# Where a two-block transformer kernel does its last attention rows, its first feed-forward load and its first half batch

**Profiler page.** One profiled execution on the slowest core, in us unless ns is written; L12 is line 12 of the kernel. 1 busy time (PEld: TensorE's weight loads), 2 busy tenths in 40 slices (PEclk: granted clock), 3 DMA queues, 4 the chain that ended last, 5 costly groups with the idle time before them and its releaser, 6 DMA issues. The chain is left out here.

```text
span 593.7 us, 14336 instructions
## 1 busy us (share of the span) xinstructions
PE 525.4 (88%) x5104; PEld 446.1 (75%) x5104; DVE 447.6 (75%) x1056; ACT 371.5 (63%) x588; POOL 294.1 (50%) x269
## 2 busy tenths in 40 slices
PE   2596998989898988989395889999999999999997
PEld 2375776868677776867284669989999999999997
DVE  2728798988888897976393788888878788878862
ACT  2224787776777685876223766666667666776750
POOL 0500524645444454373145456656666666666642
PEclk9978899999999999999879699999999999999999
DMA  9702038351708071232404211122221122222112
GB/s 223 184 17 67 18 109 281 89 158 40 181 3 216 3 196 28 73 81 72 116 1 125 81 45 59 63 76 79 79 79 61 63 79 79 79 79 79 36 35 72
DMA packets 52192, 52.07 MB, mean 88 GB/s; under 512 B 3608, under 2 KB 51376, under 8 KB 52152
## 3 DMA queue, kind: packets, MB, share of 16 engines
q1 hardware_dynamic: 49800, 50.06, 29.3%
q10 hardware_dynamic: 2352, 1.47, 1.1%
HBM read 34.72 MB, written 16.79 MB: 87 GB/s over the span
## 5 line engine op out<-in xcount | busy, mean ns | idle before, releaser
L1669 PE MATMUL bank<-signs,act_hi 128*128 128x256 f32 x512 | 124.0, 281 | 0.5 <-DVE act_lo L1764 0.4
L1669 PE MATMUL bank<-signs,act_lo 128*128 128x256 f32 x512 | 123.9, 281 | 0.0
L1708 ACT ACTIVATE bank<-bank,ffn_small 128x512 f32<-128x512 f32 x128 | 94.9, 752 | 38.9 <-PE bank L1657 38.9
L1764 DVE TENSOR_TENSOR act_lo<-bank,act_hi 128x512 fp32r<-128x512 f32 x128 | 86.8, 690 | 24.0 <-ACT bank L1708 21.7
L1669 PEld LDWEIGHTS bank<-signs,act_hi 128*128 128x128 f32 x512 | 96.4, 188 | 3.8 <-DVE act_lo L1764 1.2
L1669 PEld LDWEIGHTS bank<-signs,act_lo 128*128 128x128 f32 x512 | 96.4, 188 | 2.6
L1706 ACT ACTIVATE act_hi<-bank,ffn_small 128x512 fp32r<-128x512 f32 x64 | 50.0, 782 | 33.6 <-PE bank L1657 33.6
L1829 POOL TENSOR_TENSOR y<-y,y_tmp 128x256 f32<-128x256 f32 x64 | 47.3, 740 | 33.3 <-DVE y_tmp L1773 33.3
L1762 DVE CAST act_hi<-bank 128x512 fp32r<-128x512 f32 x64 | 43.8, 684 | 24.7 <-ACT bank L1708 24.7
L1657 PE MATMUL bank<-h_hi,signs 128*128 128x512 f32 x128 | 54.6, 426 | 4.3 <-PEq L171 4.3
L916 ACT COPY prob_t<-bank 128x512 f32<-128x512 f32 x64 | 34.5, 591 | 35.4 <-PE bank L543 35.4
(11 more groups left out here) (186 smaller groups left out, 1266.4 us busy)
## 6 DMA issues: line engine op xcount, KB each, us to landing
x_pair<-x_between SPq DMA_DIRECT2D x16, 512.0 KB, 3.9
out<-y SPq DMA_DIRECT2D x15, 512.0 KB, 2.9
x_pair<-in_x SPq DMA_DIRECT2D x24, 256.0 KB, 4.0
x_win<-in_x SPq DMA_DIRECT2D x16, 256.0 KB, 4.2
x_between<-x_win SPq DMA_DIRECT2D x16, 256.0 KB
x_rest<-in_x SPq DMA_DIRECT2D x8, 256.0 KB
x_between<-x_rest SPq DMA_DIRECT2D x8, 256.0 KB
f_gate_now<-gates_between SPq DMA_DIRECT2D x16, 128.0 KB, 3.7
```

Of the source, the lines that this page charges most:

```text
L1669: done = nc.tensor.matmul(result[t % 2][:, 0:E], a[:, par, f, t * P:(t + 1) * P], w2_sign[:, f, :], start=f == 0 and a is act_hi, stop=f = ...
L1708: nc.scalar.activation(bank, bank, ACT.Gelu, scale=alpha1[:, f:f + 1], bias=bias1[:, f:f + 1]).then_inc(gelu_done, 1)
L1764: nc.vector.tensor_tensor(act_lo[:, par, f, :], bank, act_hi[:, par, f, :].bitcast(F32), ALU.subtract).then_inc(act_lo_ready, 1)
```

**Starting point.**

- median of three runs: 589.21 us (589.14 to 594.13)
- the profiled execution's own time: 595.77 us
- its span: 593.7 us
- TensorE matmul busy: 525.4 us (88%)
- VectorE busy: 447.6 us (75%)
- ScalarE busy: 371.5 us (63%)
- GpSimd busy: 294.1 us (50%)
- load of a unit's rows (x_pair<-x_between, 512 KB), issue to landing: 3.9 us (median)

**Task.**

```python
sa, ca, ga, sb, cb, gb = silu(c) @ wmod            # per batch, gates kept away from 0
h = layernorm(x) * (1 + ca) + sa
q, k, v = h @ Wq + bq, h @ Wk + bk, h @ Wv + bv    # 16 heads of 16
# row 0 attends to all rows; the other rows, from row 1 on:
# windows of 64 rows, one in every 128, attend inside themselves; rows between windows get zeros
out = concat([gctx, local], axis=1) @ Wo + bo
x = x + ga * out
h = layernorm(x) * (1 + cb) + sb
h = gelu(h @ binarize(w1).T + b1)                  # 1024 hidden
x = x + gb * (h @ binarize(w2).T + b2)
```

**Modification.** The first block no longer projects, gates and adds the last batch's attended rows; the feed-forward does it between the steps of its first unit, and SyncE stores them there (`attended_out`, `gate_attended`, `add_attended`). The tiles that this needs are kept for both blocks (`LastRows`). The load of the first unit's rows is issued in iteration NB - 2 instead of NB - 1. In the prologue, batch 0's first half is normalised, turned and projected before its second half; the weights of keys and queries have a semaphore of their own, and the value weights are split later; the max hops of batch 0's row 0 move into iteration 0 and the first scores are shifted in the prologue. Row 0's last steps stand a little earlier in the ninth iteration.

```diff
-RING_FIRST = ("X00", "X01", "X10", "X11", "K0", "Q0", "K1", "Q1", "G")
+RING_FIRST = ("X00", "X01", "K0", "Q0", "K1", "Q1", "X10", "X11", "G")
...
 # SyncE, first block
-                if isinstance(b, int) and b == NB - 1:
+                if isinstance(b, int) and b == NB - 2:
                     load_unit(0)
...
-                if known_from(b, 1):
+                if known_from(b, 1) and known_below(b, NB):
                     store_win(b - 1, 1 - par)
...
 # TensorE, iteration
                 if cur:
                     project_v(b, 0)
+                if isinstance(b, int) and b == 0:
+                    global_hop(0)
+                if cur:
                     project_v(b, 1)
+                if isinstance(b, int) and b == 0:
+                    global_hop_back(0)
+                if cur:
                     scores(b, 1)
-                if prev:
-                    turn_inverse(b - 1, 1)
                 if isinstance(b, int) and b == NB:
                     global_out()
                 if prev:
+                    turn_inverse(b - 1, 1)
...
+                if isinstance(b, int) and b == 0:
+
+                    pe.wait_ge(gates_ready, 1)
...
-                if prev:
+                if prev and cur:
                     window_out(b - 1, 1 - par, 0)
...
 # TensorE, prologue
-            turn_x(0, 0, 1, 0)
-            turn_x(0, 0, 1, 1)
-            global_tokens()
             pe.wait_ge(weights_ready, 1)
             project(0, "K0", WK, 0)
             project(0, "Q0", WQ, 0)
+            global_tokens()
+            project(0, "K1", WK, 1)
             global_queries()
-            pe.wait_ge(setup_loaded, 16 * 7)
-            pe.wait_ge(masks_ready, 1)
+            scores(0, 0)
+            project(0, "Q1", WQ, 1)
+            pe.wait_ge(masks_ready, 2)
             global_directions()
             value_bias_out()
-            scores(0, 0)
-            project(0, "K1", WK, 1)
-            project(0, "Q1", WQ, 1)
+            turn_x(0, 0, 1, 0)
+            turn_x(0, 0, 1, 1)
+            pe.wait_ge(weights_ready, 2)
+            taken("X10", 0)
+            taken("X11", 0)
+            global_scores(0, 0)
             modulations(((SB, 3), (CB, 4)), mod_rest_loaded, mod_rest_full)
             gate_products()
-            global_scores(0, 0)
-            global_hop(0)
-            global_hop_back(0)
...
 # VectorE, prologue
-            statistics(0, 1)
-            normalise(0, 0, 0)
-            global_statistics()
-            normalise(0, 0, 1)
+            statistics(0, 0)
+            low_parts(WK, w_k)
+            normalise(0, 0, 0)
+            low_parts(WQ, w_q[:]).then_inc(weights_ready, 1)
+            dve.wait_ge(small_loaded, 16 * 3)
+            dve.wait_ge(ident_loaded, 16)
...
+            low_first_h(0)
+            low_first_h(1)
+            global_statistics()
+            statistics(0, 1)
             normalise_tokens()
...
+            shift_scores(0, 0)
...
 # SyncE, feed-forward
-            sp.wait_ge(x1_stored, 16 * X1_STORES * NB)
+            last_win = list(attended(x1[NB - 1], last_rows.x_win[:, last_par, :, :]))
+            sp.wait_ge(x1_stored, 16 * (X1_STORES * NB - len(last_win)))
...
+                if isinstance(v, int) and v == 0:
+                    sp.wait_ge(last_rows.win_added, 2 * NB)
+                    for dram, tile in last_win:
+                        sp.dma_start(dram, tile).then_inc(x1_stored, 16)
...
 # TensorE, feed-forward
+            def attended_out(two):
+
+                for p in (2 * two, 2 * two + 1):
+                    for c in range(EC):
+                        done = nc.tensor.matmul(result[two][:, (p % 2) * E:(p % 2 + 1) * E],
+                                                last_rows.ctx_full[:, last_par, c, p * P:(p + 1) * P],
+                                                last_rows.w_o[:, c, :], start=c == 0, stop=c == EC - 1)
+                done.then_inc(rows_full, 1)
...
                     if cur:
                         up(v, par, f)
+                    if isinstance(v, int) and v == 0 and f < 2:
+                        attended_out(f)
...
 # VectorE, feed-forward
+            def gate_attended(two):
+
+                dve.wait_ge(rows_full, two + 1)
+                gate = last_rows.gate_now[:, last_par, :].unsqueeze(1).broadcast_to([P, 2, E])
+                nc.vector.tensor_tensor(last_rows.attn_tmp[:, two, :].rearrange("p (t e) -> p t e", e=E),
+                                        result[two][:].rearrange("p (t e) -> p t e", e=E), gate,
+                                        ALU.mult).then_inc(rows_gated, 1)
...
                         low_activation(v, par, f)
+                    if isinstance(v, int) and v == 0 and 1 <= f <= 2:
+                        gate_attended(f - 1)
...
 # GpSimd, feed-forward
+                    if isinstance(v, int) and v == 0 and 1 <= f <= 2:
+                        add_attended(f - 1)
```

More of the change, by code:

```diff
@@ L27 @@
 EPS = 1e-5
-DVE_BEFORE, DVE_FIRST, DVE_STEPS = 19, 12, 12
+DVE_BEFORE, DVE_FIRST, DVE_STEPS = 20, 11, 12
 F_BEFORE, F_STEPS = 2, 6
@@ L72, in ring_uses @@
         return list(RING_FIRST)
-    uses = [n for n in RING if 0 <= it + RING_LAG.get(n, 1) < NB]
+    uses = [n for n in RING if 0 <= it + RING_LAG.get(n, 1) < NB and not (it == NB and n in ("W0", "W1"))]
     return uses + RING_LAST if it == NB - 1 else uses
@@ L108, in adaln_block @@
         first = FirstUnit(sb, sem)
+        last_rows = LastRows(sb, sem)
         signs = sb("signs", [P, 2 * FC * E], F32R)
@@ L114, in adaln_block @@
         psum = [ctx.enter_context(nc.psum_tensor(f"bank{i}", [P, 512], F32)) for i in range(8)]
-        phase_a(nc, psum, ident, modt, neg_half, x_pair, h_full, h_hi, h_lo, first, ffn, x1_stored, x_in_loaded,
+        phase_a(nc, psum, ident, modt, neg_half, x_pair, h_full, h_hi, h_lo, first, last_rows, ffn, x1_stored, x_in_loaded,
                 x, wq, bq, wk, bk, wv, bv, wo, bo, w1, w1t, b1, w2t, b2, ct, wmod, wkt, ident_in, hmask_in, gates, x1)
-        phase_b(nc, psum, ident, modt, neg_half, x_pair, h_full, h_hi, h_lo, first, ffn, x1_stored, x_in_loaded, gates, x1, out)
+        phase_b(nc, psum, ident, modt, neg_half, x_pair, h_full, h_hi, h_lo, first, last_rows, ffn, x1_stored, x_in_loaded, gates, x1, out)
 class FfnWeights:
@@ L155, in __init__, with attended @@
         self.h_new = h_full[:, 1, :].rearrange("p (c n) -> p c n", c=EC)
+class LastRows:
+    def __init__(self, sb, sem):
+        self.w_o = sb("w_o", [P, EC, E])
+        self.ctx_full = sb("ctx_full", [P, 2, EC, HALF])
+        self.attn_tmp = sb("attn_tmp", [P, 2, 512])
+        self.gate_now = sb("gate_now", [P, 2, E])
+        self.x_win = sb("x_win", [P, 2, 4, E])
+        self.win_added = sem("win_added")
+def attended(batch, tile):
+    view = batch.rearrange("(p r) e -> r p e", r=256)
+    yield view[1:65, :, :], tile[0:64, 0:4, :]
+    yield view[129:193, :, :], tile[64:128, 0:4, :]
 def ffn_units(dram):
@@ L166, in unit_at, with phase_a @@
     return v + 1 - 2 * par
-def phase_a(nc, psum, ident, modt, neg_half, x_pair, h_full, h_hi, h_lo, first, ffn, x1_stored, x_in_loaded,
+def phase_a(nc, psum, ident, modt, neg_half, x_pair, h_full, h_hi, h_lo, first, last_rows, ffn, x1_stored, x_in_loaded,
             x, wq, bq, wk, bk, wv, bv, wo, bo, w1, w1t, b1, w2t, b2, ct, wmod, wkt, ident_in, hmask_in, gates, x1):
@@ L176, in sem @@
             return ctx.enter_context(nc.semaphore(name))
-        WQ, WK, WV = range(3)
+        WK, WQ, WV = range(3)
         w_q = sb("w_q", [P, EC, E])
@@ L181, in phase_a @@
         w_kt = sb("w_kt", [P, EC, E])
-        w_o = sb("w_o", [P, EC, E])
+        w_o, ctx_full, attn_tmp = last_rows.w_o, last_rows.ctx_full, last_rows.attn_tmp
+        gate_now, x_win, win_added = last_rows.gate_now, last_rows.x_win, last_rows.win_added
         w_hi = sb("w_hi", [P, 3, EC, E], F32R)
@@ L199, in phase_a @@
         x_ln = x_pair
-        x_win = sb("x_win", [P, 2, 4, E])
         x_rest = sb("x_rest", [P, 4, E])
@@ L217, in phase_a @@
         inv_t = sb("inv_t", [P, HALF])
-        ctx_full = sb("ctx_full", [P, 2, EC, HALF])
-        attn_tmp = sb("attn_tmp", [P, 2, 512])
-        gate_now = sb("gate_now", [P, 2, E])
         gated_bias = sb("gated_bias", [P, 2, E])
@@ L279, in phase_a @@
         mod_rest_loaded = sem("mod_rest_loaded")
-        qkv_loaded = sem("qkv_loaded")
+        qk_loaded = sem("qk_loaded")
+        small_loaded = sem("small_loaded")
         ident_loaded = sem("ident_loaded")
@@ L326, in phase_a @@
         win_biased = sem("win_biased")
-        win_added = sem("win_added")
         g_var_ready = sem("g_var_ready")
@@ L351, in transfers @@
             if half == 0:
-                yield view[1:65, :, :], tile[0:64, 0:4, :]
-                yield view[129:193, :, :], tile[64:128, 0:4, :]
+                yield from attended(batch, tile)
             else:
@@ L737, in iteration @@
                     project_v(b, 0)
```

(103 more changed lines are left out.)

**Forecast.** The prediction took VectorE to bound the kernel in the last batch. It summed 9 us there, 2.5 at the block boundary and 5 in the prologue to 16.5 us, giving 572.7 us, range 566 to 580.

**After the run.** Run time went down by 2.9%.

The changed kernel took 574.6 us (median of four executions, 573.42 to 575.79) beside 591.67 us of the kernel before: a ratio of 0.9705, 95% interval 0.9635 to 0.9776. The profiled execution took 574.81 us, its span is 572.7 us.

The account below looks back on a forecast made before the run.

Parts of the forecast that it names:

- The early load: Last batch: the first unit's rows, loaded one batch earlier, lie ready, so VectorE's whole wait goes; about 9 us.
- The passage between the blocks: Block boundary: the feed-forward opens near 320, but VectorE first waits there for unit 1's load; 2.5 us gained.
- The prologue: Before the batch loop: projections start some 8 us sooner, the rest still follows at the slow matmul rate; 5 us kept.
- A rival: Old prologue with idle matmuls: the faster rate is the gain, kernel 7 us or more faster, 585 us or less; no chance given.
- The way to a slower kernel: Prologue: VectorE stands behind weights and small loads, 8 us; moved work delays the feed-forward 4 us more: 592 us; slower 0.02.

**Why the prediction was right in its sum and off in its terms.**

The forecast was 572.7 us (16.5 us off the 589.21 us then known of the kernel before) and the measured time 574.6 us, inside its range of 566 to 580. It was a sum of three terms, 9 + 2.5 + 5 = 16.5 us. Undone one at a time, the three parts are worth 7.7, 1.6 and 7.5 us, together 16.8 us, beside the 17.1 us between the medians (591.67 and 574.6). Two terms were too high, by 1.3 and 0.9 us, and one too low by 2.5, a third of its true size. That the sum came out so close is luck: the errors cancel.

**The main cause is two parts of equal size.** With the old prologue alone put back the kernel took 582.1 us, with the first unit's load alone put back 582.33 us, against 574.6 us. Either undone costs 7.5 to 7.7 us by the medians (7.6 and 6.6 by the ratios to the kernel before).

**The early load: said 9 us, worth 7.7.** The forecast was that VectorE's whole wait of 8.87 us in the last batch goes. The wait did go, and with it TensorE's idle time of 9.73 us behind it (0.77 is left) and ScalarE's of 9.98 (0.55 is left). What was missed is the return: VectorE now reaches the first unit's normalisation sooner in GpSimd's addition to the rows between windows, and takes 2.86 us for it instead of 1.67. With the load put back, the statistics were 9.15 us later, and the work behind the normalisation 7.95 us.

**The passage between the blocks: said 2.5 us, worth 1.6 by the medians.** With the last rows put back into the first block, and row 0's last steps in their old order, the kernel took 576.16 us. The mechanism held: the block opened earlier (303.5 us against 308.1 with the last rows put back), but VectorE's idle time ahead of the second unit's rows was then 6.76 us, 3.0 of it behind the opening, since their load is issued only at 302.68, when row 0's store has landed. The size is not settled: 1.6 us by the medians, 0.4 by the ratios to the kernel before that was timed beside each, and 2.4 in the traces, where the turning of the second unit's rows comes 2.8 us later with the last rows put back and 0.4 of that is there ahead of the passage. That the wait hides the moved matmuls is right as well, but only just, for they take 3.34 + 1.89 us in the feed-forward where the forecast had 3.69: with the second unit's rows loaded early VectorE started 3.8 us sooner and the kernel gained only 1.1 us by the medians. In that trace TensorE, with eight of the moved matmuls at the slower of its two matmul rates (3.62 us, where the other eight take 1.89), is the last to arrive.

**The prologue: said 5 us, worth 7.5.** This is the term that was mis-sized. The forecast let the projections start some 8 us sooner and then took 3 of these back, since the rest of the prologue still follows "before the loop, at the same slow matmul rate, with VectorE's gates now on its path". The first half was right: the first projection starts at 17.74 us, against 26.40 in the kernel before and 26.18 with the old prologue alone put back. Most of that is VectorE, which in the kernel before stands for the second half's rows before it normalises the first half:

```profile
16.11 1.41 DVE L1056 BATCH_NORM_STATS2 stats<-x_pair 128x6 f32<-128x256 f32 x4 [5.86 <-DMA x_pair<-in_x]
...
18.05 1.37 DVE L1076 TENSOR_SCALAR x_n<-x_pair,mean_var,rstd 128x256 f32<-128x256 f32 x4
```

In the changed kernel it normalises the first half 7.0 us sooner:

```profile
11.03 1.38 DVE L1111 TENSOR_SCALAR x_n<-x_pair,mean_var,rstd 128x256 f32<-128x256 f32 x4 [0.92 <-POOL rstd L1471]
```

The step that failed is the second: nothing was taken back before the loop. The lead over the kernel with the old prologue put back was 8.4 us at the first projection and 10.4 at the loop's first value matmul (36.91 against 47.29). Two things were missed there. The maximum over row 0's scores moved into the loop: with the old prologue TensorE waits 2.42 and 0.77 us for its two steps right ahead of the loop, in the changed kernel they stand between the value projections, without a wait:

```profile
38.53 0.38 PE L620 MATMUL bank<-ident,g_max 128*1 128x128 f32 x2
...
40.45 0.38 PE L625 MATMUL bank<-ones,g_top 1*128 1x1 f32 x2
```

And the slow rate did not hold: from 21.7 us on the matmuls ran at the faster rate, and the first scores took 1.10 us where the trace of before has 1.98. (With the old prologue put back the rate rose too, at 29.4 us, so the rate is not what sets these two apart.)

What is given back is given back in the first iteration: against the old prologue put back, TensorE's second, third and fourth scores of the first batch come 11.95, 8.15 and 6.71 us sooner, and the third scores of the last batch 6.67. In this iteration of the changed kernel TensorE stands 3.4 us ahead of the third scores, until VectorE has shifted the second by their maximum, as its waits show (engine, what it would write, what it waited for: us in total, times, longest):

```profile
PE bank L548 <- DVE prob L1066: 3.4, 1, 3.4
```

VectorE has the gates, batch 1's statistics and its normalisation ahead of that shift, and TensorE's matmuls behind the wait are at the slower rate again (1.92 us for scores that take 1.10). With the old prologue put back no wait of TensorE in the first iteration is longer than 1.0 us. So VectorE's gates do cost, as forecast, but in the loop, and out of a lead that had grown.

**Order more than rate.** A rival was that the new prologue gains because TensorE is kept busy and so runs faster. Idle matmuls put into the old prologue did raise the rate there (0.23 us from start to start from 26 us on, where the trace of before has 0.43), and the kernel took 0.9975 of its time, interval 0.9938 to 1.0013: at most 3.7 us less. Its loop still began 8.7 us later than with the new order (45.65 against 36.91). So the larger part of the gain comes from what waits for what: the first projection needs only half the rows and two of the three weights, the maximum over row 0's scores no longer holds the loop's start, and the first scores are shifted before the loop. What each of these is worth by itself was not measured.

**The way to a slower kernel did not come.** It was that VectorE would stand in the new prologue behind weights and small loads, and that the moved work would delay the feed-forward. The three small loads that VectorE needs first (the head mask and the biases of queries and keys) were on the chip 6.8 to 7.1 us after their issue, where before they took 12.2 to 12.5; they are now issued ahead of three large weights, and the bias of the values, still issued behind these, took 13.7. None of VectorE's waits in the new prologue was longer than 2.63 us. And with the last rows put back the second unit's rows are turned later, not sooner.

**What to carry to other kernels.**

A load that an engine first uses in a stage bound by that engine is to be issued as soon as its tile is free, ahead of that stage's own loads: here one line was worth 7.7 us. Work moved behind a barrier is free only as long as the engine that takes it waits for something else there; when that wait is later taken away, the moved work is the next bound. And a lead at the start of an in-order pipeline is to be read some stages later, since the engine with the fullest list can give part of it back: here 11.95 us at the second scores of the first batch were 6.71 at the fourth.

**What the runs showed of the hardware.**

Some of VectorE's operations stand until a GpSimd operation beside them is over. The two small multiplications into `bias_heads` took 2.86 us in the kernel before, beside GpSimd's clearing of `v_diag` from 26.20 to 29.71, and 0.41 us in the changed kernel, where the clearing is over at 4.26 us. In the kernel before they ended at 29.79, 0.08 us after the clearing. In the timeline of the kernel before:

```profile
26.93 2.86 DVE L1390 TENSOR_SCALAR bias_heads<-hmask,bias_k 128x64 f32<-128x64 f32 x2
```

The same operation in the timeline of the changed kernel:

```profile
22.75 0.41 DVE L1435 TENSOR_SCALAR bias_heads<-hmask,bias_k 128x64 f32<-128x64 f32 x2
```

The first unit's normalisation of four tiles goes the same way. It took between 1.67 us, with a short overlap with GpSimd's addition, and 3.32 us with a long one, and in all seven traces it ended 1.11 to 1.13 us after the addition. In the feed-forward's first unit, beside three GpSimd operations in a row, four tiles took 4.33 us. Not every operation is held: the reduction into `stacked` took 0.26 us beside the same clearing (26.49, in the kernel before) and 0.26 us without it. The Trainium skill (GPSIMD Engine Reference, Specifications) says that GpSimd shares its SBUF interfaces with VectorE, and that the two contend when VectorE's instruction is in a two-port mode or has two inputs in SBUF. These rows agree in that some operations are held and others not, and they put a price on it; in which mode VectorE's instructions ran, no row shows.

With the same prologue, TensorE's matmuls went over to the faster rate at 29.4 us in one execution and at 41.7 us in another, and the batch loop started 4.1 us apart (47.29 and 51.37). What decides it, and what spreads the times of the kernel before between 589 and 596 us, these runs don't show. The granted clock of the profile does not show this change of rate in every place: in the trace of the changed kernel it is 1.00 (2.4 GHz) both from 17.8 to 21.6 us and from 22.8 to 24.2, with matmuls 0.43 us apart in the first stretch and 0.23 in the second. In the trace of before it is 1.00 from 26.4 to 32.0 us and 0.50 (1.2 GHz) from 38.6 to 41.6, with matmuls 0.43 us apart in both. So the distance from start to start tells the rate here.
